# Four attention layers on eight cores: the third layer's first sums tile by tile, two factors through one bank, and four GpSimd tiles split with TensorE

## What was changed

- **Factors.** Head 7's factor goes through PSUM slot 2 and not through `acc`, behind the sums of chunks 0 and 1; head 6's goes through slot 2 as well, behind chunk 3. VectorE reads head 2's factor from its SBUF copy from chunk 2 on. ScalarE copies head 7's factor after its tiles of chunk 3, and head 6's after its tile of chunk 6.
- **Refills.** Those of heads 4 and 5 both come behind chunk 5; they came behind chunk 4, three of them.
- **First sums.** The eight tiles of chunks 0 and 1 are summed one after the other, each as soon as it is ready.
- **First tile.** ScalarE makes tile (0,3) straight from `acc`, ahead of the copy of head 3's factor.
- **Split tiles.** For (0,3), (1,3), (8,3) and (9,3) ScalarE leaves out the second instruction and scales the 128 x 32 values by c3 instead; TensorE adds a second product, of the scaled values with `edge`.
- **Shares.** GpSimd has 21 tiles (chunks 3, 5, 9, 11 and 13 give it two) and VectorE 43.
- **Order ahead of the tiles.** VectorE's `shift(1)` comes ahead of `dm3`, and ScalarE's exponentials of c3 and d3 behind both halves of the other one.

```diff
--- before.py
+++ after.py
@@ -59,12 +59,13 @@
 PIECES3 = (range(0, 4), range(4, 7), range(7, 8))
 
 CHUNKS3 = H3 * T // 4
-REFILL = 3
-SHARED = (3, 5, 9, 12)
+SHARED = (3, 5, 9, 11, 13)
+SPLIT3 = ((0, 3), (1, 3), (8, 3), (9, 3))
+SINGLY = 2
 G0_DONE = 13
-FACTORS_SPREAD = (2, 3, 0, 1, 7, 4, 5, 6)
+FACTORS_SPREAD = (2, 3, 0, 1, 7, 6, 4, 5)
 ROW_TILE = 32
-FACTORS_KEPT = (3, 7, 2, 6)
+FACTORS_KEPT = (3, 2, 7, 6)
 
 
 def by_gpsimd(n):
@@ -139,7 +140,7 @@
     "r3_psum fac3_ready v3_ready "
 
 
-    "p3_ready t3_ready p3_pool pv3_done o3_ready on3_psum on3_read cn3_ready cT3_psum cT3_ready o3_psum x_done")
+    "p3_ready v3c_ready t3_ready p3_pool pv3_done o3_ready on3_psum on3_read cn3_ready cT3_psum cT3_ready o3_psum x_done")
 
 
 class Links:
@@ -223,6 +224,7 @@
         cn3 = hn[:]
         v3 = sb("v3", [P, T, H3, SLOT3])
 
+        v3_scaled = sb("v3_scaled", [P, len(SPLIT3), SLOT3])
         bnst = sb("bnst", [P, T, 6])
         mv = sb("mv", [P, T, 2])
         rstd, minus_half = (sb(n, [P, T]) for n in ("rstd", "minus_half"))
@@ -331,6 +333,10 @@
             if k in by_gpsimd(n):
                 return pool_ring3[POOL_ORDER.index((n, k)) % len(pool_ring3)]
             return ring3[VECTOR_ORDER.index((n, k)) % len(ring3)]
+
+        def v3c(n, k):
+
+            return v3_scaled[:, SPLIT3.index((n, k)), :]
 
 
         sums3 = acc[:].rearrange("p i c -> p (i c)")
@@ -893,40 +899,80 @@
                 row_factors((2, 3), (slots[2], accs))
                 pe.wait_ge(S["v3_ready"], 1)
                 row_factors((0, 1), slots)
-                pe.wait_ge(S["fac3_ready"], 1)
-                row_factors((7,), (accs,))
-                for n in range(CHUNKS3):
+
+                def empty_rows(g):
+
+                    for i in range(NH):
+                        mm(sums3[:, i * HALF:(i + 1) * HALF], sv3[0:1, g * P:(g + 1) * P],
+                           empty_row[:, i * HALF:(i + 1) * HALF], start=True, stop=False)
+
+                def tile_ready(n, k):
+
+                    if k in by_gpsimd(n):
+                        pe.wait_ge(S["p3_pool"], POOL_ORDER.index((n, k)) + 1)
+                    else:
+                        pe.wait_ge(S["p3_ready"], VECTOR_ORDER.index((n, k)) + 1)
+                    if (n, k) in SPLIT3:
+                        pe.wait_ge(S["v3c_ready"], SPLIT3.index((n, k)) + 1)
+
+                def weighted(n, k, i):
+
                     g, c = n // T, n % T
-                    if n == T - REFILL:
-
-                        for k in range(3):
-                            pe.wait_ge(S["p3_ready"], VECTOR_ORDER.index((T - 1, k)) + 1)
-                            row_factors((4 + k,), slots[k:k + 1])
-                    if n == G0_DONE:
-
-                        pe.wait_ge(S["o3_ready"], 1)
-                        pe.wait_ge(S["p3_ready"], VECTOR_ORDER.index((CHUNKS3 - 1, 0)) + 1)
-                        transpose_blocks(sums3_nat[0], tA).then_inc(S["on3_psum"], 1)
-                    if c == 0:
-
-                        if g == 0:
-                            pe.wait_ge(S["fac3_ready"], 2)
-                        else:
-                            pe.wait_ge(S["o3_ready"], 1)
-                        for i in range(NH):
-                            mm(sums3[:, i * HALF:(i + 1) * HALF], sv3[0:1, g * P:(g + 1) * P],
-                               empty_row[:, i * HALF:(i + 1) * HALF], start=True, stop=False)
-
-                    pe.wait_ge(S["p3_ready"], tiles_until(VECTOR_ORDER, n))
-                    pe.wait_ge(S["p3_pool"], tiles_until(POOL_ORDER, n))
+                    rs, cs = slice(32 * k, 32 * k + 32), slice(i * HALF, (i + 1) * HALF)
+                    if (n, k) in SPLIT3:
+                        mm(sums3[rs, cs], v3c(n, k), edge[:, c, cs], start=False, stop=False)
+                    return mm(sums3[rs, cs], v3[:, c, 4 * g + k, :], tile3(n, k)[:, cs],
+                              start=False, stop=(c == T - 1))
+
+                def chunk(n):
+
+                    for k in range(4):
+                        tile_ready(n, k)
                     for i in range(NH):
-                        for h in range(4):
-                            last = mm(sums3[32 * h:32 * h + 32, i * HALF:(i + 1) * HALF], v3[:, c, 4 * g + h, :],
-                                      tile3(n, h)[:, i * HALF:(i + 1) * HALF],
-                                      start=False, stop=(c == T - 1))
+                        for k in range(4):
+                            last = weighted(n, k, i)
                         if n == CHUNKS3 - 1 and i == 0:
                             last.then_inc(S["pv3_done"], 1)
                     last.then_inc(S["pv3_done"], 1)
+
+                def refill(k):
+
+                    pe.wait_ge(S["p3_ready"], VECTOR_ORDER.index((T - 1, k)) + 1)
+                    row_factors((4 + k,), slots[k:k + 1])
+
+                pe.wait_ge(S["fac3_ready"], 1)
+                empty_rows(0)
+
+                singly = [nk for nk in VECTOR_ORDER if nk[0] < SINGLY]
+                singly.insert(4, (0, 3))
+                singly.append((1, 3))
+                for at, (n, k) in enumerate(singly):
+                    tile_ready(n, k)
+                    for i in range(NH):
+                        last = weighted(n, k, i)
+                    if (n, k) == (0, 3):
+                        last.then_inc(S["pv3_done"], 1)
+                last.then_inc(S["pv3_done"], 1)
+                pe.wait_ge(S["fac3_ready"], 2)
+                row_factors((7,), (slots[2],))
+                chunk(2)
+                chunk(3)
+                pe.wait_ge(S["fac3_ready"], 3)
+                row_factors((6,), (slots[2],))
+                chunk(4)
+                chunk(5)
+                refill(0)
+                refill(1)
+                chunk(6)
+                chunk(7)
+                pe.wait_ge(S["o3_ready"], 1)
+                empty_rows(1)
+                for n in range(T, CHUNKS3):
+                    if n == G0_DONE:
+
+                        pe.wait_ge(S["p3_ready"], VECTOR_ORDER.index((CHUNKS3 - 1, 0)) + 1)
+                        transpose_blocks(sums3_nat[0], tA).then_inc(S["on3_psum"], 1)
+                    chunk(n)
                 for i in range(2):
                     pe.wait_ge(S["o3_ready"], i + 2)
                     transpose_half(sums3_nat[1], tC, i).then_inc(S["on3_psum"], 1)
@@ -1135,10 +1181,9 @@
                     cs = slice(i * HALF, (i + 1) * HALF)
                     act.wait_ge(S["s3_shifted"], i + 1)
                     go(tB[:, cs], tA[:, cs], ACT.Exp, scale=-(1 - ALPHA)).then_inc(S["r3_ready"], 1)
-                    if i == 0:
-                        act.wait_ge(S["dm3_ready"], 1)
-                        go(c3, dm3, ACT.Exp, scale=1 - ALPHA)
-                        go(d3, dm3, ACT.Exp, scale=ALPHA).then_inc(S["c3_ready"], 1)
+                act.wait_ge(S["dm3_ready"], 1)
+                go(c3, dm3, ACT.Exp, scale=1 - ALPHA)
+                go(d3, dm3, ACT.Exp, scale=ALPHA).then_inc(S["c3_ready"], 1)
 
                 def keep_factors(h, src):
                     act.wait_ge(S["r3_psum"], FACTORS_SPREAD.index(h) + 1)
@@ -1146,7 +1191,6 @@
 
                 accs = acc[:].rearrange("p i c -> p (i c)")
                 act.wait_ge(S["nc3_ready"], 1)
-                keep_factors(3, accs)
                 for n in range(CHUNKS3):
                     g, c = n // T, n % T
                     for k in by_gpsimd(n):
@@ -1156,16 +1200,30 @@
                         if before >= 0:
                             act.wait_ge(S["pv3_done"], POOL_ORDER[before][0] + 1)
 
-                        act.wait_ge(S["fac3_ready"], FACTORS_KEPT.index(h) + 1)
+                        if n == 0:
+                            act.wait_ge(S["r3_psum"], FACTORS_SPREAD.index(h) + 1)
+                        else:
+                            act.wait_ge(S["fac3_ready"], FACTORS_KEPT.index(h) + 1)
                         tile = tile3(n, k)
-                        link(go(tile, fac3[h], ACT.Relu, bias=nc3[:, c, h:h + 1]))
-                        go(tile, tile, ACT.Identity, bias=c3[:, c, h:h + 1]).then_inc(S["t3_ready"], 1)
+                        factor = accs if n == 0 else fac3[h]
+                        if (n, k) in SPLIT3:
+
+                            go(tile, factor, ACT.Relu, bias=nc3[:, c, h:h + 1]).then_inc(S["t3_ready"], 1)
+                            if n == 0:
+                                keep_factors(3, accs)
+                                act.wait_ge(S["v3_ready"], 1)
+                            go(v3c(n, k), v3[:, c, h, :], ACT.Copy,
+                               scale=c3[:, c, h:h + 1]).then_inc(S["v3c_ready"], 1)
+                        else:
+                            link(go(tile, factor, ACT.Relu, bias=nc3[:, c, h:h + 1]))
+                            go(tile, tile, ACT.Identity, bias=c3[:, c, h:h + 1]).then_inc(S["t3_ready"], 1)
 
                     if n == 1:
-                        keep_factors(7, accs)
```

(13 more changed lines are left out.)

## The computation

```python
def _L3_gnn_ref(x, adj, prior, W, a_src, a_dst, beta_tilde, W_out):   # D = 128, H = 8, dh = 16
    x_proj = jnp.einsum('bnd,hdf->bhnf', x, W)
    e_src = jnp.einsum('bhnf,hf->bhn', x_proj, a_src)
    e_dst = jnp.einsum('bhnf,hf->bhn', x_proj, a_dst)
    e = jax.nn.leaky_relu(e_src[..., :, None] + e_dst[..., None, :], ALPHA)
    beta = jax.nn.softplus(beta_tilde)
    e = e + (beta * jnp.log(prior + EPS))[:, None, :, :]
    e = jnp.where(adj[None, None, :, :] > 0, e, neg_inf)
    attn = jax.nn.softmax(e, axis=-1)
    h = jnp.einsum('bhij,bhjf->bhif', attn, x_proj)
    h = h.transpose(0, 2, 1, 3).reshape(B, N, D)
    return h @ W_out.T

h = jnp.maximum(_layernorm(x, axis=-1), 0.0)
x = x + _L3_gnn_ref(h, adj, adj[None], ...)
```

## Where the time went without the edit

| what | before |
|---|---|
| time, median of 3 runs | 290.96 us (289.24 to 291.01) |
| the profiled execution: its time, span of its slowest core | 289.9 us, 288.1 us |
| spans of the 8 cores | 286.0 to 288.1 us |
| granted TensorE clock, mean of a core | 0.952 to 0.970 |
| busy: PE, DVE, ACT, POOL | 252.4, 240.4, 205.6, 185.4 us |
| chain that ended last: PE, DVE, ACT, issue, POOL | 64%, 21%, 9%, 4%, 2% |

### One profiled run, no edit

How to read it: one execution, slowest core, us unless ns; L and a number is a source line. 1 busy time by engine, 2 the same in 40 slices (tenths; PEclk the granted TensorE clock), 3 DMA queues, 4 the chain that set the end, 5 groups by cost and what they waited for, 6 DMA issues and landing times.

```text
span 288.1 us, 5318 instructions; the slowest of 8 cores (286.0 to 288.1 us)
## 1 busy us (share of the span) xinstructions
PE 252.4 (88%) x2029; PEld 137.9 (48%) x2029; DVE 240.4 (83%) x438; ACT 205.6 (71%) x295; POOL 185.4 (64%) x131
## 2 busy tenths in 40 slices
PE   3988779899897889979999999999997498689885
PEld 3642122223134678946667777777764122122324
DVE  4387999998998588697997999999758989989953
ACT  1336857678759489755899889878545999689921
POOL 7483187575644500139999999999520699967950
PEclk9999999999999999999999999999999759687999
DMA  4899000000000020003440000000000000000001
GB/s 110 212 334 325 15 0 3 0 2 0 0 3 1 2 73 0 2 0 89 135 143 3 0 2 2 2 0 3 2 1 0 0 2 0 0 2 0 0 2 73
DMA packets 3912, 11.15 MB, mean 39 GB/s; under 512 B 688, under 2 KB 944, under 8 KB 3888
## 3 DMA queue, kind: packets, MB, share of 16 engines
q1 hardware_dynamic: 3600, 10.16, 11.3%
q10 hardware_dynamic: 288, 0.66, 0.8%
HBM read 10.29 MB, written 0.52 MB: 38 GB/s over the span
## 4 chain that ended last, share of the span: by engine, by line
PE 64%; DVE 21%; ACT 9%; issue 4%; POOL 2%; DVEq 0%; POOLq 0%; ACTq 0%
PE psum L524 11%; PE acc L924 8%; PE acc L773 6%; PE psum L751 6%; PE acc L658 6%; DVE ring L1626 3%; PE psum L736 3%; PE psum L634 3%; PE acc L736 2%; DVE maskB L1261 2%; DVE ring L1333 2%; ACT ring L1005 2%; PE acc L917 2%; PE psum L530 2%; DVE tiles L1626 1%
## 5 line engine op out<-in xcount | busy, mean ns | idle before, releaser
L510 POOL TENSOR_TENSOR tiles<-tiles,edge 128x1024 f32<-128x1024 f32 x20 | 46.8, 2378 | 18.2 <-ACT tiles L1162 18.2
L1005 ACT ACTIVATE ring<-psum 128x1024 f32<-128x1024 f32 x32 | 31.1, 1021 | 18.0 <-PE psum L642 18.0
L1475 DVE CUSTOM_DVE_ANT_0 ring<-psum,maskB 128x1024 f32<-128x1024 f32 x32 | 38.9, 1217 | 0.0
L457 POOL TENSOR_TENSOR xs<-xs,tC 128x512 f32<-128x512 f32 x13 | 20.1, 1548 | 27.4 <-DVE tC L1343 27.4
L1088 ACT ACTIVATE ring<-ring,small 128x1024 f32<-128x1024 f32 x32 | 36.7, 1146 | 0.2 <-DVE small L1475 0.2
L924 PE MATMUL acc<-tiles,v 128*32 128x512 f32 x128 | 34.9, 690 | 1.1 <-POOL tiles L510 1.1
L524 PE MATMUL psum<-ident,ring 128*128 128x128 f32 x256 | 33.6, 273 | 0.0
L524 PEld LDWEIGHTS psum<-ident,ring 128*128 128x128 f32 x256 | 29.4, 140 | 5.5 <-issue 1.9
L1626 DVE SCALAR_TENSOR_TENSOR ring<-psum,vn,edge 128x1024 f32<-128x1024 f32 x24 | 29.1, 1277 | 2.8 <-issue 1.4
L471 POOL TENSOR_SCALAR maskB<-v 128x1024 bf16<-128x1024 int32 x8 | 29.0, 3637 | 2.6 <-issue 1.3
L924 PE MATMUL acc<-ring,v 128*32 128x512 f32 x96 | 28.0, 751 | 1.1 <-DVE hT L1626 1.1
(11 more groups left out here) (275 smaller groups left out, 677.6 us busy)
## 6 DMA issues: line engine op xcount, KB each, us to landing
edge<-in_adjT SPq DMA_DIRECT2D x8, 512.0 KB, 12.7
v<-in_adj SPq DMA_DIRECT2D x8, 512.0 KB, 3.6
rows<-in_rows ACTq DMA_DIRECT2D x1, 640.0 KB, 9.1
xin<-in_x SPq DMA_DIRECT2D x2, 256.0 KB, 3.6
out<-xs SPq DMA_DIRECT2D x2, 256.0 KB, 2.1
wT<-in_matrices SPq DMA_DIRECT2D x1, 320.0 KB, 15.2
wT<-in_matrices SPq DMA_DIRECT2D x1, 256.0 KB, 4.7
w<-in_L_gnn_W SPq DMA_DIRECT2D x2, 64.0 KB, 14.9
```

What stands on the lines that cost most here:

```text
L510: pool.tensor_tensor(tile, tile, edge[:, n % T, :], ALU.mult).then_inc(S["p3_pool"], 1)
L1005: go(ring[:, u % RING, :], slot[slot0(u)], ACT.Exp, scale=SCALE).then_inc(S["e0_done"], 1)
L1475: v.tensor_tensor_reduce(out=ring[:, w % RING, :], in0=slot[1 - w % 2], in1=maskB[:, w // H0, :], scale=-SCALE, scalar=-FLOOR, op0=ALU.add ...
```

## Forecast, written ahead of the run

VectorE and GpSimd were both taken to bound the third layer's weighted sums, with TensorE setting when buffers and factors come free. GpSimd ending at 279.7 us against 277.3 and VectorE near 278 gave +3 us: 294.0 us, range 287.5 to 301.0.

## Timing with the edit

Slower: a run takes 0.67% more time than it did.

The changed kernel takes 292.05 us (median of 13 runs, 291.11 to 293.52) against 290.86 us for the kernel before (13 runs, 288.88 to 292.83): a ratio of 1.0067, with a 95% interval of 1.0041 to 1.0093. It is slower by about two thirds of a per cent, which is more than the measurement's uncertainty and less than 1%. Its profiled execution took 292.65 us, with a span of 290.5 us on the slowest core, core 2; the other seven had 287.9 to 288.8 us. Core 2 came to this layer 2 us late, so its rows of after are to be read against their own start.

A forecast was written before the change was run, and what follows sets the result against it.

The forecast's parts named there:

- What was taken away: Third layer's weighted sums: one VectorE tile (1.2 us) less, an earlier GpSimd start, and TensorE's idle time until 227.25 us gone.
- GpSimd's start: Start of GpSimd's tiles in the third layer: moves from 224.2 us to about 221 us.
- the 1 x 512 rows: TensorE's rows ahead of the first sums: run at the full clock instead of in 3.77 us.
- Factor 7 comes late and GpSimd starves: Behind the first sums: ScalarE waits for factor 7; GpSimd's five tiles end near 232.6 us, its sixth comes near 242.3 us.
- the eight first sums: Chunks 0 and 1, summed tile by tile: 15 us from about 223.5 us, until 238.5 us, neighbours overlapping by 0.46 us.
- GpSimd's rate: GpSimd's last sixteen tiles: 2.33 us each, ending at 279.7 us against 277.3 us before.
- The refills hold VectorE: Refills behind chunk 5: they hold VectorE until about 252 us, and it ends near 278 us.
- The sum: Whole kernel: all terms together add 3 us, giving 294.0 us.
- The strongest way to the other side: First sums overlap more, TensorE through at 231 us, both engines end near 273 us: 286.5 us; faster by over 1%: 0.24.

The follow-up runs named there:

- the kernel with both edits: Changed kernel with factor 7's multiplies behind the first two lone sums and head 2's four VectorE tiles reading slot 1 in PSUM; 292.6 us, ratio 1.0112.

## Review

### Why the prediction was right, and where its steps were not

The forecast was 294.0 us, in a range of 287.5 to 301.0 us; measured were 292.05 us, 1.2 us over the kernel before where 3 us were forecast. The direction was right and the size more than twice too large: 0.67% was measured, which lies in the band within 1% that had a chance of 0.32, and not in the favoured one, slower by over 1%, with 0.44. Of the two large terms, one was too large and one was missing.

**Main cause.** The kernel got slower because GpSimd now ends the stretch, and it ends 2.6 us later than before: behind VectorE's copy `dmaxb`, just ahead of the tiles, its last product ends at 60.6 us on the median core, before at 58.0 us (VectorE's last tile then ended at 59.1 us). GpSimd starts earlier, has one product more and about the same gaps, which nearly cancel; what tips it is 3.0 us in three products of 3.33 to 3.36 us, where 2.34 us is usual. They collide with VectorE tiles that read head 2's factor from SBUF, and of these four tiles two grew to 2.97 and 3.39 us from 1.27 us. The same read put alone into the kernel before cost 5.7 us (ratio 1.0196). With these four tiles reading PSUM in the changed kernel, the products took 2.34 us again and the median span of a core fell from 288.4 to 286.9 us, that of the kernel before. The kernel's time, which the slowest core sets, fell by less (ratio 1.0036 in place of 1.0067, with intervals that overlap), and the rest of the gain went into waits that the collisions had hidden.

**What was taken away.** GpSimd's start was forecast about 3 us earlier and came 3.0 us earlier; the 1 x 512 rows ahead of the sums took 1.98 us in place of 3.77 us, as forecast. Both steps held.

**Factor 7 comes late and GpSimd starves.** The step was that head 7's factor, put behind the first eight sums, comes too late for ScalarE and leaves GpSimd without work. Right in kind: ScalarE waited 4.52 us for it and GpSimd 4.21 us. The forecast was a gap near 10 us. The term that was too large is the eight first sums: 15 us forecast, 10.5 us measured, from 225.9 to 236.4 us on core 2. I let neighbours overlap by one instruction. The trace shows the four strips side by side from 228.8 us on, and only the strip with the two split tiles, 16 instructions from 228.8 to 236.4 us, as the one that lasts. That brought GpSimd's restart 3.4 us ahead of the forecast; the other 2 us of the smaller gap are five products that ended later than forecast, 1.0 us of it by a collision. Summed chunk by chunk again, they took 8.7 us but started 0.9 us later, factor 7 came 0.8 us earlier, and the kernel took 294.21 us: undoing the lone sums did not make it faster.

**Is that gap a cost by itself?** Not in the measured time. With factor 7 ahead of six of the eight sums the gap went, GpSimd ended 1.8 us earlier, and the kernel took 292.9 and 293.1 us: another tile of head 2 now collided, 2.98 in place of 1.27 us, and VectorE ended 1.8 us later. With that edit and the reads from PSUM together, the one core that kept the full clock behind the first sums did the stretch in 67.9 us in place of 70.8 us, but the others met the half clock later on and the kernel took 292.6 us. So the gap is a cost once the collisions are gone and the clock holds.

**GpSimd's rate.** I took 2.33 us for each of its last sixteen products, 37.3 us; they took 39.36 us, as two of them took 3.36 us. This step left out that the diff changes where one operand of VectorE's tiles comes from. Too long a gap and too short products cancelled in part: I had GpSimd ending 62.9 us behind the copy, and it was 60.6 us. That the forecast of 3.2 us later lies near the measured 2.6 us is luck, as the one counts from the slowest core's old end (59.7 us) and the other from the median core's (58.0 us).

**The refills hold VectorE.** The step was that VectorE waits for the factors of heads 4 and 5, which TensorE now spreads only behind chunk 5. I had VectorE's first tile of the second group near 252 us, which is 34.4 us behind the copy of the profiled core before, and its end 0.5 us later. It came at 32.6 us behind the copy (252.17 us on core 2, which reached this layer 2 us late, so that the near match with 252 us is chance), and VectorE ended as before (59.0 against 59.1 us). It did not wait there: the two tiles of 4.80 us, 2.3 us longer than two tiles from PSUM, filled the time. With the reads from PSUM, a wait of 2.87 us stood there openly.

**The sum.** I set GpSimd's new end against GpSimd's old end on the profiled core, 277.3 us, as if that had set the end. That core is the slowest of eight, and its GpSimd had waited 2.75 and 2.05 us where others waited 0.8 to 2.0 and 1.4 to 1.7 us. On a middle core VectorE ended 1.1 us behind GpSimd and set the end. So a GpSimd that ends 2.6 us later put the last tile 1.5 us later, and the end of the last sums 1.1 us (61.6 to 62.7 us behind the copy).

**The strongest way to the other side** was 286.5 us, if lone tiles overlapped more, with TensorE through at 231 us, 13.4 us behind the copy. They did overlap more, but TensorE was through only at 16.9 us, and ScalarE had factor 7 at 18 us, 4.5 us too late.

What stays open is why the clock falls to its lower level on some cores and not on others with the same program; no run here tells. No run split the 1.1 us exactly between the gap and the collisions, since each, taken away alone, moved the other. And no run kept GpSimd at 20 tiles: the 2.3 us of its 21st product are read from the rows, and what the old sharing would give is not shown.

### What to carry to other kernels

When a change moves an operand, look at what the other engines do in that moment: a source moved from PSUM to SBUF made a 1.27 us instruction take up to 3.4 us and lengthened the other engine's by 1.0 us, and it did so too where this move alone was made and no wait and no count changed. When two engines deliver to a third, set the new end of one against the old end of whichever was last, on more than one core. And when taking a wait away gives nothing, look at what it had kept apart: here GpSimd's gap was the only time in which such a tile ran undisturbed.

### What was not expected of the hardware

- **VectorE and GpSimd take turns.** A VectorE `scalar_tensor_tensor` of 128 x 1024 f32 with both tensors in SBUF took 1.27 us with GpSimd idle, 2.97 and 3.39 us with its products running, and such a product took 3.33 to 3.36 us in place of 2.34 us. With one tensor in PSUM VectorE's tiles took 1.27 to 1.28 us on the mean beside the same products (the run in which head 2's tiles read PSUM). Which of the two is held goes by the start: a tile that started 0.03 us ahead of a product took 1.27 us and the product 3.46 us; one that started 0.01 us behind took 3.41 us and the product 2.34 us.
- **Lone tiles on different strips run side by side.** By the records of core 2, the first instruction of tile (0,3) starts at 228.80 us, together with the first of (1,2), which stands twelve instructions ahead of it in the program and had to wait for its own strip (PE; start us, us, operation):

```profile
...
228.77 1.08 PE L924 MATMUL acc<-ring,v 128*32 128x512 f32 x3
228.80 1.06 PE L923 MATMUL acc<-edge,v_scaled 128*32 128x512 f32 x1
...
229.62 0.76 PE L924 MATMUL acc<-ring,v 128*32 128x512 f32 x3
229.66 0.73 PE L923 MATMUL acc<-edge,v_scaled 128*32 128x512 f32 x1
...
```

  Four plain instructions had started before, one after the other: those of (0,2). The three at 228.77 us (x3) are then the first ones of (1,2), (0,0) and (0,1). From there on three strips of plain tiles (x3) go along with the split one (L923). In the Trainium skill, the page TensorE: Matmul & The Clock Gate, section "The mechanism", says that matmuls start and end in program order. By that rule such starts, together on four strips, would need the four instructions to stand next to each other in the program; these don't, so here the records and the page differ, and the records decided the 10.5 us.
- **The clock differs between cores of one run.** In the kernel with both edits, core 0 was granted the full clock from 247 to 267 us and core 3 a mean of 0.66, between the levels of 1.2 and 2.4 GHz; core 3 had waited 1.85 us for VectorE ahead of the refill at 247.95 us, as core 0 had ahead of its own at 247.71 us. The spans ended 5.2 us apart.
